# Two steps of the MLP pipeline move from the tail into slots 5 and 6 of the last attention step

## The chip, the cores and the metric

One core of one Trainium2 chip runs the whole kernel in one launch. The metric is the device time of one execution in microseconds (us), lower is better. TensorE (PE) does the matrix products, VectorE (DVE), ScalarE (ACT) and GpSimd (POOL) the rest, and SyncE (SP) issues the DMA transfers. The five instruction streams are written by hand and meet only in semaphores.

## The reference, cut to what matters

A transformer block with adaptive layer norm, for 16 batches of 256 tokens and 128 features (16 heads of 64, 4 key/value heads, MLP width 512, all float32):

```python
mod = (silu(c) @ wmod)                      # per batch: sa, ca, ga, sb, cb, gb
h = layernorm(x) * (1 + ca) + sa
x = x + ga * attention(h)                   # rotary, softmax, product with V, @ Wo + bo
h = layernorm(x) * (1 + cb) + sb
x = x + gb * (gelu(h @ bw1.T + b1) @ bw2.T + b2)   # bw: signs of w times a mean
```

## The kernel before, in words

**Attention steps.** `attention_steps` (line 155) runs one body per batch. Each body has eight slots (0 to 7), and `SLOTS` (line 60) lists by hand what each slot holds, in order: the two score products S0 and S1 of a pair of heads, the products with V (m), and "units", which are small pieces that write one of four PSUM banks `unit_ps` each: transposes of q and k, the row maxima (s), reciprocals spread over rows (bc), the output product (yT), its transpose back (zT). All engines walk the same list and each takes what it has to do; `slot_parts` (line 204) filters it. The step of batch 15 is the last one with attention; it has `attn` and `out` but no preparation of a next batch, so most units of a full step are missing in it. After it the tail (`st.tail`, ten slots, `TAIL_AT` at line 126) finishes batch 15: pair 7's product with V in slot 0, the reciprocals in slot 3, four bc units in slots 5 and 6, yT in slots 7 and 8, zT in slot 9.

**MLP steps.** The MLP runs as a software pipeline after attention, and `mlp_step_at(n)` (line 169) says what step n holds, for n from -2 to 17. On TensorE (line 1013) a step issues, in this order: the first layer of batch n (`ff1`, eight products, lines 1031 and 1032), the transpose of batch n-2's result (`store`, line 1039), the transpose of the normalised batch n+2 (`norm`, line 1046), and the second layer of batch n-1 (`ff2`, eight products, line 1054). ScalarE (line 616) makes h from the transposed batch n+1 (line 625), the gated result z of batch n-2 (line 631), and four Gelus of batch n (line 636). VectorE (line 808) normalises batch n+2 (line 696), splits h of batch n+1 into a high and a low part (lines 817 and 819), takes the statistics of batch n+3 (lines 682 to 690), and adds batch n-2 to x (line 828), whose transfer out SP issues (line 467). GpSimd (line 533) does the power -1/2 of the variance of batch n+3 (line 488). Step -2 therefore holds only the transpose of batch 0 (already normalised in batch 14's attention step), the statistics of batch 1 and their power; step -1 holds h of batch 0, the normalisation and transpose of batch 1, and the statistics of batch 2. Each of these values has one buffer (`stats`, `rstd`, `xn`, `h_t`), so each step waits for readers of the step before.

**What sets the order around the change.** Before, `mlp_steps_beside_tail` (line 175) puts steps -2 and -1 behind tail slot 0 and step s-1 behind tail slot s, so that the first MLP transpose comes after the last product with V. On TensorE step -2 waits for all exponentials (line 1015), step 0 for the last readers of the unit banks (lines 1018 to 1022). ScalarE copies the last product with V (line 657) in tail slot 1. GpSimd subtracts for split pairs of heads (1, 3, 4, 5, 7; line 515), which TensorE needs for the last two products of the pair (line 999); in slot 7 of a step that is the work for pair 7.

**Banks.** There are eight PSUM banks: `score_ps` 0 and 1, `o_ps` 0 and 1, `unit_ps` 0 to 3. The MLP's transposed input `mlp_xt_ps` lies in `score_ps[0]` and its transposed output `mlp_zt_ps` in `unit_ps[3]` (line 351); `ff1` uses `unit_ps` 0 to 2.

Of the kernel before, what the change touches and what calls it, by code (L numbers as in the profile page):

```python
# [122 lines left out]
UNIT_BANK = unit_banks()  # L123
TAIL_BANK = {u: (u[1] % 2 if u[0] == "bc" else int(u[0] == "zT")) for u in OUT_UNITS}
TAIL_SLOTS, TAIL_RECIPROCALS_AT = 10, 3
TAIL_AT = {("bc", 4): 5, ("bc", 5): 5, ("bc", 6): 6, ("bc", 7): 6, ("yT", 0): 7, ("yT", 1): 8, ("zT", 0): 9}


# [43 lines left out]
                store=n >= 2)  # L172


def mlp_steps_beside_tail(s, body):


    for n in ((-2, -1) if s == 0 else (s - 1,)):
        body(mlp_step_at(n))


def mlp_steps(body):

    for n in range(TAIL_SLOTS - 1, B + 2):
        body(mlp_step_at(n))


# [55 lines left out]

def bank(st, place):

    return TAIL_BANK[ALL_UNITS[place][1]] if st.tail else UNIT_BANK[place]


# [14 lines left out]
def adaln_layer(nc, x, wq, wkv, wo, bo, w1, b1, w2, b2, c, wmod, cos, sin, out):  # L263
    ctx = ExitStack()
    with ctx:
# [82 lines left out]

        score_ps, o_ps, unit_ps = banks("score_ps", 2), banks("o_ps", 2), banks("unit_ps", 4)

        mlp_xt_ps, mlp_zt_ps, ff2_ps = score_ps[0][:, 0:N], unit_ps[3][:, 0:N], o_ps[0][:, 0:N]
        tail_ps = [score_ps[1], o_ps[1]]

        def ff1_half(n, k):
# [118 lines left out]
        @block.gpsimd  # L473
        def _(pool):
            pool.memset(ident[:, :], 0.0).then_inc(ident_zero, 1)
            pool.memset(minus_half[:, :], -0.5).then_inc(consts_ready, 1)
            pool.wait_ge(ident_zero, 1)
            pool.affine_select(out=ident[:, :], in_=ident[:, :], compare_op=ALU.not_equal, fill=1.0,
                               base=0, pattern=[[-1, P]], channel_multiplier=1).then_inc(ident_ready, 1)
            for i in range(2):  # L480
                pool.memset(v_hi[i][:, :, :, DH:DH + 1].bitcast(F32), 1.0)
                pool.memset(v_whole[i][:, :, :, DH:DH + 1], 1.0)
                pool.memset(v_lo[i][:, :, :, DH:DH + 1].bitcast(F32), 0.0).then_inc(consts_ready, 1)

            def rsqrt(done):

                pool.wait_ge(ln_var, done)
                pool.tensor_tensor(rstd[:, :], var_eps[:, :], minus_half[:, :], ALU.pow).then_inc(ln_rstd, 1)

            pool.wait_ge(consts_ready, 5)  # L490

            def rotation(st, ch, n, part):

                k, heads = QKV_ORDER.index((ch, n)), 4 if n == 2 else 8
                total = rot_sum[k % 2][:, 0:heads, :]
                high, low = (qk_rot[:, ch, 8 * n:8 * n + heads, i, :] for i in range(2))
                if part == 0:
                    pool.wait_ge(rot_parts, st.count(6, k + 1, 1))
                    if st.number != -1 or k >= 2:
                        pool.wait_ge(rot_ready, st.count(6, k - 1, 1))  # L500
                    pool.tensor_tensor(total, rot_a[k % 2][:, 0:heads, :], rot_b[k % 2][:, 0:heads, :],  # L501
                                       ALU.add).then_inc(rot_summed, 1)
                if part == 1:
                    pool.wait_ge(rot_high, st.count(6, k + 1, 1))
                    pool.tensor_tensor(low, total, high.bitcast(F32), ALU.subtract).then_inc(rot_ready, 1)  # L505

            def step(st):
                for s in range(TAIL_SLOTS if st.tail else PAIRS):
                    for place, w in slot_order(st, s):
                        if w[0] == "rstd":  # L510
                            rsqrt(st.count(1, 1, 2))
                        if w == ("scores", 1) and s in SPLIT_PAIRS:
                            for jc in range(C):
                                pool.wait_ge(probs_ready, st.count(16, 2 * s + jc + 1))
                                pool.tensor_tensor(probs_lo[s % 2][:, jc, :, :], probs[s % 2][:, jc, :, :],  # L515
                                                   probs_hi[s % 2][:, jc, :, :].bitcast(F32),
                                                   ALU.subtract).then_inc(pool_lo_ready, 1)
                        if w[0] == "qkv":
                            rotation(st, *w[1:], 0)
                            k = QKV_ORDER.index(w[1:])  # L520
                            if not st.attn and 1 <= k <= 3:
                                rotation(st, *QKV_ORDER[k - 1], 1)
                        if w == ("scores", 1):
                            for w in rotated(st, s, False):
                                rotation(st, *w, 1)
                    for w in rotated(st, s, True):
                        if QKV_ORDER.index(w) >= 3:
                            rotation(st, *w, 1)

            rsqrt(1)  # L530
            attention_steps(pool, step)

            def mlp_step(st):
                if st.stats:
                    rsqrt(st.count(1, B + 1, 3))

            for s in range(TAIL_SLOTS):
                mlp_steps_beside_tail(s, mlp_step)
            mlp_steps(mlp_step)


        @block.scalar
        def _(act):
# [95 lines left out]
            def step(st):  # L639
                for s in range(TAIL_SLOTS if st.tail else PAIRS):  # L640
                    for place, w in slot_order(st, s):
                        if place is not None:
                            unit(st, place, w)
                        elif w[0] == "scores":

                            jc = w[1]
                            act.wait_ge(scores_full, st.count(16, 2 * s + jc + 1))
                            ins = act.activation(probs[s % 2][:, jc, :, :].rearrange("p h i -> p (h i)"),  # L648
                                                 score_ps[jc][:, :], ACT.Exp, scale=SCALE)
                            if s in SPLIT_PAIRS:  # L650
                                ins = act.activation(probs_hi[s % 2][:, jc, :, :].rearrange("p h i -> p (h i)"),  # L651
                                                     score_ps[jc][:, :], ACT.Exp, scale=SCALE)
                            ins.then_inc(probs_ready, 1)
                        elif w[0] == "un":

                            act.wait_ge(pv_done, st.count(8, s - 1))
                            act.activation(o_un[:, (s - 2) % 8, :, :].rearrange("p h i -> p (h i)"), o_ps[s % 2][0:DH + 1, :],  # L657
                                           ACT.Copy).then_inc(o_un_ready, 1)
                        if w == ("scores", 1):
                            for w in rotated(st, s, False):  # L660
                                rotation_high(st, *w)
                    for w in rotated(st, s, True):
                        rotation_high(st, *w)
                    if st.number == -1 and s == SIGNS_AT:
                        signs()
                    if st.tail:
                        mlp_steps_beside_tail(s, mlp_step)

            attention_steps(act, step)

# [4 lines left out]
        def _(dve):  # L675
# [156 lines left out]
            def step(st):  # L832
                for s in range(TAIL_SLOTS if st.tail else PAIRS):
                    for place, w in slot_order(st, s):
                        if place is not None:
                            unit(st, place, w)
                        elif w[0] == "stats":
                            if st.number == -1:
                                dve.wait_ge(x_in, 48)
                            statistics(st.count(1, 1, 2), 0 if st.number == B - 2 else st.batch(2))  # L840
                        elif w[0] == "norm":
                            normalise_tokens(st.count(1, 1, 2), 0 if st.number == B - 2 else st.batch(2))
                        elif w[0] == "recip":
                            reciprocals(st, w[1], -w[1])
                    if st.number == -1 and s == SIGNS_AT:
                        gates()
                        alphas()
                    if st.tail:
                        mlp_steps_beside_tail(s, mlp_step)

            dve.wait_ge(rope_in, 32)
            attention_steps(dve, step)
# [5 lines left out]
        def _(pe):  # L858
# [153 lines left out]

            def mlp_step(st):
                if st.number == -2:
                    pe.wait_ge(probs_ready, 2 * B * PAIRS)
                if st.number == 0:

# [39 lines left out]
            def step(st):  # L1057
# [5 lines left out]
                for s in range(TAIL_SLOTS if st.tail else PAIRS):  # L1063
# [6 lines left out]
                            product_with_v(st, s, w[1])  # L1070
                    if st.number == -1 and s == SIGNS_AT:
                        signs()
                    if st.tail:
                        mlp_steps_beside_tail(s, mlp_step)

            attention_steps(pe, step)

# [28 lines left out]
```

## Time and profile before

| | us |
|---|---|
| median of 3 runs | 713.3 (711.74 to 713.76) |
| the profiled execution, its own time | 712.71 |
| its span, first to last instruction | 710.9 |
| PE busy | 672.1 (95%) |
| ACT busy | 551.4 (78%) |
| DVE busy | 515.1 (72%) |
| POOL busy | 430.6 (61%) |

The profiled execution's time is its span and 1.8 us around it. Times inside the trace count from the start of the span. An engine's busy time is a sum over its instructions; the granted clock of TensorE is a share of 2.4 GHz (0.50 is 1.2 GHz). In a timeline a row gives the start, the length and the instruction, and in brackets how long the engine had been idle and what released it.

### The profile page before, as it was taken

To read this page: it belongs to the slowest core of one execution; us is meant where nothing else is said; L and a number is where in the kernel's file an instruction comes from. 1 tells how busy PE (TensorE), PEld (TensorE's weight loads), DVE (VectorE), ACT (ScalarE), POOL (GpSimd) and SP (SyncE) were. 2 spreads that over 40 slices of the span, in tenths; PEclk is the share of its full clock that TensorE was granted. 3 is DMA by queue.
4 is the path that set the end of the run, shared out by engine and by line. 5 is a ranking of instruction groups with operands and counts; after the bars stand their busy time and mean duration, and the time that the engine had idled before them with its cause. 6 is when DMAs were issued, how large, how long until landed. Compare 5 with 4: busy or idle time off the path is not lost.

```text
span 710.9 us, 13528 instructions
## 1 busy us (share of the span) xinstructions
PE 672.1 (95%) x3733; PEld 523.1 (74%) x3733; DVE 515.1 (72%) x1195; ACT 551.4 (78%) x1148; POOL 430.6 (61%) x397
## 2 busy tenths in 40 slices
PE   3488999999999999999999999999999999997897
PEld 3366777777878787878777777778777878666786
DVE  5556787887777777777787878777777777657673
ACT  3558887878788788878788878787887878766586
POOL 0447675867767676858576758577676768452110
PEclk9679999999999999999999999999999999998999
DMA  8011111111111111110201111111101111100111
GB/s 239 13 31 31 33 33 32 32 34 31 28 30 22 31 31 32 29 33 16 46 17 31 31 32 31 31 31 31 30 18 32 31 34 32 33 17 9 31 38 45
DMA packets 31580, 24.75 MB, mean 35 GB/s; under 512 B 16688, under 2 KB 26944, under 8 KB 31552
## 3 DMA queue, kind: packets, MB, share of 16 engines
q1 hardware_dynamic: 31552, 24.40, 16.3%
q8 instruction: 14, 0.23, 0.1%
q14 instruction: 14, 0.11, 0.1%
HBM read 4.47 MB, written 2.10 MB: 9 GB/s over the span
## 4 chain that ended last, share of the span: by engine, by line
PE 89%; DVE 3%; ACT 2%; issue 1%; POOL 1%; DMA 1%; SPq 0%; DVEq 0%; POOLq 0%
PE o_ps L999 15%; PE o_ps L989 11%; PE unit_ps L937 9%; PE score_ps L972 8%; PE score_ps L974 8%; PE unit_ps L926 8%; PE unit_ps L953 8%; PE o_ps L1054 4%; PE unit_ps L911 3%; PE unit_ps L912 3%; PE unit_ps L913 3%; PE unit_ps L947 2%; PE unit_ps L941 2%; DVE o_t L763 1%; PE unit_ps L1032 1%
## 5 line engine op out<-in xcount | busy, mean ns | idle before, releaser
L515 POOL TENSOR_TENSOR probs_lo<-probs,probs_hi 128x512 fp32r<-128x512 f32 x160 | 202.4, 1284 | 72.5 <-ACT probs_hi L651 72.5
L758 DVE TENSOR_REDUCE w_all<-unit_ps 128x2 f32<-128x512 f32 x256 | 166.0, 685 | 51.9 <-PE unit_ps L937 50.4
L501 POOL TENSOR_TENSOR rot_sum<-rot_a,rot_b 128x512 f32<-128x512 f32 (+1 forms) x96 | 104.8, 1098 | 106.7 <-DVE rot_b L750 106.5
L648 ACT ACTIVATE probs<-score_ps 128x512 f32<-128x512 f32 x256 | 150.5, 588 | 20.6 <-PE score_ps L974 18.0
L505 POOL TENSOR_TENSOR qk_rot<-rot_sum,qk_rot 128x512 fp32r<-128x512 f32 (+1 forms) x96 | 105.1, 1102 | 36.0 <-ACT qk_rot L600 36.0
L937 PEld LDWEIGHTS unit_ps<-k_hi,q_hilo 128*128 128x128 f32 x512 | 89.1, 192 | 42.8 <-issue 18.5
L937 PE MATMUL unit_ps<-k_hi,q_hilo 128*128 128x256 f32 x512 | 118.3, 319 | 2.1 <-ACT q_hilo L582 1.6
L972 PE MATMUL score_ps<-q_hilo,k_hi 128*128 128x512 f32 x256 | 113.4, 443 | 1.6 <-DMA q_him<-neg_max_t 1.6
L926 PEld LDWEIGHTS unit_ps<-ident_r,qk_rot 128*128 128x128 f32 x640 | 102.0, 194 | 16.9 <-issue 4.6
L926 PE MATMUL unit_ps<-ident_r,qk_rot 128*128 128x128 f32 x640 | 109.7, 263 | 4.5 <-POOL qk_rot L505 4.2
L763 DVE TENSOR_TENSOR o_t<-o_un,unit_ps 64x256 f32<-64x256 f32 x248 | 103.5, 417 | 5.7 <-PE unit_ps L947 1.3
L974 PE MATMUL score_ps<-q_him,k_lo 65*128 65x512 f32 x256 | 102.0, 398 | 0.0
L989 PE MATMUL o_ps<-probs,v_whole 128*65 128x512 f32 x192 | 98.1, 592 | 0.0
L651 ACT ACTIVATE probs_hi<-score_ps 128x512 fp32r<-128x512 f32 x160 | 94.1, 588 | 0.0
L582 ACT ACTIVATE q_hilo<-unit_ps 128x512 fp32r<-128x512 f32 x128 | 76.2, 596 | 8.5 <-PE unit_ps L926 8.3
L657 ACT ACTIVATE o_un<-o_ps 65x512 f32<-65x512 f32 x128 | 74.3, 581 | 1.9 <-PE o_ps L999 1.0
L748 DVE TENSOR_TENSOR rot_a<-unit_ps,cos_sb 128x512 f32<-128x512 f32 (+1 forms) x96 | 57.2, 596 | 24.0 <-PE unit_ps L941 16.8
L972 PEld LDWEIGHTS score_ps<-q_hilo,k_hi 128*128 128x128 f32 x256 | 48.8, 191 | 16.9 <-issue 9.3
L999 PE MATMUL o_ps<-probs_hi,v_hi 128*65 128x512 f32 x160 | 60.3, 395 | 0.0
L999 PE MATMUL o_ps<-probs_hi,v_lo 128*65 128x512 f32 x160 | 59.8, 411 | 0.0
L953 PE MATMUL unit_ps<-o_t,wo_sb 128*128 128x128 f32 x480 | 59.4, 277 | 0.0
L600 ACT ACTIVATE qk_rot<-rot_sum 128x512 fp32r<-128x512 f32 (+1 forms) x96 | 52.3, 561 | 8.5 <-POOL rot_sum L501 8.5
(119 smaller groups left out, 1128.7 us busy)
## 6 DMA issues: line engine op xcount, KB each, us to landing
q_him<-q_hilo SPq DMA_DIRECT2D x64, 256.0 KB
out_x<-w_all SPq DMA_DIRECT2D x16, 128.0 KB, 1.8
xa<-in_L_attn_x SPq DMA_DIRECT2D x3, 640.0 KB, 7.6
q_him<-neg_max_t SPq DMA_DIRECT2D x64, 4.0 KB
w_all<-in_L_attn_Wq SPq DMA_DIRECT2D x1, 512.0 KB, 4.4
w_sb<-in_L_ffn_w SPq DMA_DIRECT2D x2, 256.0 KB, 2.9
wo_sb<-in_L_attn_Wo SPq DMA_DIRECT2D x1, 512.0 KB, 7.8
sums<-o_un SPq DMA_DIRECT2D x32, 8.0 KB, 2.1
```

The source lines that it names most:

```text
L505: pool.tensor_tensor(low, total, high.bitcast(F32), ALU.subtract).then_inc(rot_ready, 1)
L515: pool.tensor_tensor(probs_lo[s % 2][:, jc, :, :], probs[s % 2][:, jc, :, :], probs_hi[s % 2][:, jc, :, :].bitcast(F32), ALU.subtract).the ...
L648: ins = act.activation(probs[s % 2][:, jc, :, :].rearrange("p h i -> p (h i)"), score_ps[jc][:, :], ACT.Exp, scale=SCALE)
L758: dve.tensor_reduce(neg_max[u[1] // 4][:, first:first + C], ps[:, :].rearrange("p (c j) -> p c j", c=C), AX.X, ALU.max, negate=True).then_ ...
L763: ins = dve.tensor_tensor(o_t[h * DH:h * DH + DH, u[1], :], o_un[0:DH, u[1], h, :], ps[h * DH:h * DH + DH, 0:N], ALU.mult)
L926: ins = pe.matmul(ps[:, part * P:(part + 1) * P], qk_rot[:, ch, first + h, :, :].rearrange("p t d -> p (t d)"), ident_r[:, :], start=True, ...
L937: ins = pe.matmul(ps[:, ch * N:(ch + 1) * N], q_hilo[par][:, h, ch * P:(ch + 1) * P], k_hi2[par][:, g, :], start=True, stop=True)
L953: ins = pe.matmul(ps[:, own], wo_sb[:, s, :], o_t[:, s, own], start=s == 0, stop=s == PAIRS - 1)
L972: pe.matmul(ps[:, :], k_hi2[par][:, g, js], q_hilo[par][:, hs, :].rearrange("p h i -> p (h i)"), start=True, stop=False)
L974: pe.matmul(ps[:, :], k_lo1[par][:, g, js], q_him[s // 2 % 2][:, s % 2 * 2:s % 2 * 2 + 2, :].rearrange("p h i -> p (h i)"), start=False, s ...
L989: ins = pe.matmul(o_ps[i][0:DH + 1, :], v_whole[par][:, jc, g, :], probs[i][:, jc, :, :].rearrange("p h i -> p (h i)"), start=jc == 0, sto ...
L999: ins = pe.matmul(o_ps[i][0:DH + 1, :], v[par][:, jc, g, :], p[i][:, jc, :, :].rearrange("p h i -> p (h i)"), start=part == 0, stop=part == 5)
```

## The change

On all four engines MLP step -2 stands at the end of slot 5 and step -1 at the end of slot 6 of batch 15's attention step; behind tail slot s stands MLP step s, which was s-1. The steps from 10 on follow the tail, where it was from 9 on. The transposed input goes to `unit_ps[3]` and the transposed output to `score_ps[0]`. In batch 15's step the units from slot 5 on that would use `unit_ps[3]` (zT of batch 14 and bc of pair 1) use `unit_ps[1]`. TensorE's wait for all exponentials moves to step 2, and step -2 waits for all row maxima. GpSimd's powers stand inside its walk of the slots too.

```diff
+EARLY_MLP_AT = {5: -2, 6: -1}
...
-def mlp_steps_beside_tail(s, body):
-    for n in ((-2, -1) if s == 0 else (s - 1,)):
-        body(mlp_step_at(n))
+def mlp_step_beside(st, s, body):
+    if st.number == B - 1 and s in EARLY_MLP_AT:
+        body(mlp_step_at(EARLY_MLP_AT[s]))
+    if st.tail:
+        body(mlp_step_at(s))
...
-    for n in range(TAIL_SLOTS - 1, B + 2):
+    for n in range(TAIL_SLOTS, B + 2):
...
 def bank(st, place):
+    if st.number == B - 1 and ALL_UNITS[place][0] >= min(EARLY_MLP_AT) and UNIT_BANK[place] == 3:
+        return 1
     return TAIL_BANK[ALL_UNITS[place][1]] if st.tail else UNIT_BANK[place]
...
-        mlp_xt_ps, mlp_zt_ps, ff2_ps = score_ps[0][:, 0:N], unit_ps[3][:, 0:N], o_ps[0][:, 0:N]
+        mlp_xt_ps, mlp_zt_ps, ff2_ps = unit_ps[3][:, 0:N], score_ps[0][:, 0:N], o_ps[0][:, 0:N]
...
                 if st.number == -2:
+                    pe.wait_ge(max_ready, 16 * B)
+                if st.number == 2:
                     pe.wait_ge(probs_ready, 2 * B * PAIRS)
...
-                    if st.tail:
-                        mlp_steps_beside_tail(s, mlp_step)
+                    mlp_step_beside(st, s, mlp_step)
```

The last edit stands in the slot loops of ACT, DVE and PE; POOL's slot loop gains the same call, and its own loop over the tail's slots behind the attention steps is gone.

## Rows read from the trace of the kernel before

**Rows 1.** The page: granted clock of TensorE in 40 slices of the span

```profile
PEclk9679999999999999999999999999999999998999
```

**Rows 2.** Busy time by stretch: stretch, its length, PE, PEld, DVE, ACT, POOL, clock, DMA

```profile
640.00:650.00 10.00, 5.94 (x28) 4.24 (x27) 6.98 (x33) 6.10 (x11) 2.35 (x4) 0.76 0.01 1
650.00:660.00 10.00, 10.00 (x59) 9.01 (x58) 6.96 (x33) 7.81 (x17) 2.07 (x3) 0.90 0.11 29
```

**Rows 3.** The chain that ended last, around the hand-over to the MLP

```profile
641.84 0.71 POOL rstd L488
642.65 0.60 DVE xn L696 x2
...
643.49 0.43 DVE h_lo L819
...
650.06 2.76 PE o_ps L1054 x8
...
654.19 1.73 PE o_ps L1054 x8
...
657.13 0.22 PE score_ps L1046 x2
657.35 1.73 PE o_ps L1054 x8
```

**Rows 4.** Timeline of PE: last product with V, the MLP's first transposes and first layer

```profile
639.96 0.81 PE L999 MATMUL o_ps<-probs_lo,v_hi 128*65 128x512 f32 x2
...
643.31 0.44 PE L1046 MATMUL score_ps<-ident,xn 128*128 128x128 f32 x2 [2.32 <-DVE xn L696]
...
646.34 0.69 PE L1046 MATMUL score_ps<-ident,xn 128*128 128x128 f32 x2 [1.13 <-DVE xn L696]
...
661.65 0.44 PE L1046 MATMUL score_ps<-ident,xn 128*128 128x128 f32 x2 [1.18 <-DVE xn L696]
```

**Rows 5.** Timeline of DVE around slots 5 to 7 of batch 15 and behind them

```profile
631.16 1.20 DVE L780 TENSOR_TENSOR recip_lo<-recip,recip_hi 128x16 fp32r<-128x16 f32 x1
635.41 0.42 DVE L768 TENSOR_TENSOR xa<-unit_ps,xa 128x256 f32<-128x256 f32 x1 [3.05 <-PE unit_ps L958]
637.16 3.60 DVE L763 TENSOR_TENSOR o_t<-o_un,unit_ps 64x256 f32<-64x256 f32 x8 [1.33 <-PE unit_ps L947]
640.79 0.48 DVE L682 BATCH_NORM_STATS2 stats<-xa 128x6 f32<-128x128 f32 x2
```

**Rows 6.** Timeline of POOL in the same stretch

```profile
631.06 2.51 POOL L515 TENSOR_TENSOR probs_lo<-probs,probs_hi 128x512 fp32r<-128x512 f32 x2 [3.50 <-ACT probs_hi L651]
637.75 2.52 POOL L515 TENSOR_TENSOR probs_lo<-probs,probs_hi 128x512 fp32r<-128x512 f32 x2 [4.17 <-ACT probs_hi L651]
```

**Rows 7.** The chain again, slot 6 of batch 15 and slot 7's scores

```profile
635.37 0.70 PE o_ps L999 x3
636.07 0.23 PE score_ps L972
```

**Rows 8.** Timeline of ACT behind the last exponentials

```profile
638.03 0.61 ACT L651 ACTIVATE probs_hi<-score_ps 128x512 fp32r<-128x512 f32 x1
...
641.49 0.58 ACT L657 ACTIVATE o_un<-o_ps 65x512 f32<-65x512 f32 x1
644.03 0.56 ACT L625 ACTIVATE h_t<-score_ps,mod 128x256 f32<-128x256 f32 x1 [1.97 <-DVE h_lo L819]
644.62 1.28 ACT L636 ACT_TABLE_LOAD   x1
645.91 1.93 ACT L636 ACTIVATE probs<-unit_ps,b_sb,alpha 128x256 f32<-128x256 f32 x4
```

**Rows 9.** Busy time by stretch: where the clock fell, and the kernel's start

```profile
645.00:646.00 1.00, 0.21 (x2) 0.01 (x1) 0.32 (x2) 0.99 (x2) 0.57 (x1) 0.59 0.00 0
...
20.00:22.00 2.00, 0.00 (x0) 0.00 (x0) 1.96 (x8) 0.32 (x2) 1.86 (x3) 0.64 0.00 0
...
32.00:34.00 2.00, 2.00 (x9) 1.71 (x8) 0.01 (x1) 1.08 (x2) 0.00 (x0) 0.50 0.00 0
```

More of the change, by code:

```diff
@@ L528, in step @@
                             rotation(st, *w, 1)
-            rsqrt(1)
-            attention_steps(pool, step)
+                    mlp_step_beside(st, s, mlp_step)
             def mlp_step(st):
@@ L535, in mlp_step @@
                     rsqrt(st.count(1, B + 1, 3))
-            for s in range(TAIL_SLOTS):
-                mlp_steps_beside_tail(s, mlp_step)
+            rsqrt(1)
+            attention_steps(pool, step)
             mlp_steps(mlp_step)
@@ L665, in step @@
                         signs()
-                    if st.tail:
-                        mlp_steps_beside_tail(s, mlp_step)
+                    mlp_step_beside(st, s, mlp_step)
             attention_steps(act, step)
@@ L847, in step @@
                         alphas()
-                    if st.tail:
-                        mlp_steps_beside_tail(s, mlp_step)
+                    mlp_step_beside(st, s, mlp_step)
             dve.wait_ge(rope_in, 32)
@@ L1072, in step @@
                         signs()
-                    if st.tail:
-                        mlp_steps_beside_tail(s, mlp_step)
+                    mlp_step_beside(st, s, mlp_step)
             attention_steps(pe, step)
```

## The prediction

> **What bounds the kernel now.** I read the page first: TensorE is busy in 95% of the span, and its clock is full except at the start and in the slices around 640 to 660 us [rows 1]. The busy time by stretch then gives the hand-over from attention to the MLP: of 640 to 650 TensorE works 5.94 us, at a mean clock of 0.76, and of 650 to 660 all of it at 0.90 [rows 2]. The two together are 2.4 + 1.0 = 3.4 us of full clock missing, or 6.8 us spent at 1.2 GHz. The chain of waits says what was waited for: from 640.8 to 649 it runs through the layer norm on DVE and POOL, not through TensorE [rows 3], and TensorE's own timeline shows the idle times before its transposes, 2.32 and 1.13 us [rows 4]. From the first second-layer product on, the chain is TensorE's: two of them start at 654.19 and 657.35, a period of 3.16 us, of which 1.73 are the eight products and 0.22 each pair of transposes; 1.43 - 2 x 0.22 = 0.99 are the first layer [rows 3]. So the start of the pipeline is bound by one loop of statistics, power, normalise, split, and the rest by TensorE.
>
> I take two anchors: the last product with V ends at 639.96 + 0.81 = 640.77 [rows 4], and the second layer of MLP batch 1 starts at 654.19 [rows 3]. Of the 13.4 us between them, only the work of steps -2 to 2 is needed on TensorE: five pairs of input transposes and one of output, three first layers, one second layer, 6 x 0.22 + 3 x 0.99 + 1.73 = 6.0 us. The change can gain at most the 7.4 us left over plus the 0.44 us of the two transposes that go elsewhere.
>
> **What the two moved steps cost in slots 5 to 7.** Nothing is added or removed; each instruction moves. No DMA belongs to steps -2 and -1; SP's queue is touched only where it waits.
>
> *Step -2, slot 5.* TensorE gets one pair of transposes, 0.22. Its waits (normalised batch 0, all maxima) are long met. DVE takes the statistics behind `recip_lo`, which ends at 632.36 [rows 5], and then waited until 635.41 anyway: hidden. The power follows POOL's two subtractions, which end at 633.57 [rows 6], and is done before 635. If that cover were gone it would cost 0.71.
>
> *Step -1, slot 6, TensorE.* The transpose waits for DVE, and behind it on TensorE's queue stand the scores of slot 7. DVE adds batch 14 to x at 635.41 for 0.42 [rows 5]; 0.22 later that is 636.05. Normalising takes 0.60 [rows 3], so 636.65. TensorE would be free at 636.07 [rows 7] + 0.22 = 636.29: it waits 0.36, and after a wait the pair takes 0.44 [rows 4]. Slot 7's first score starts at 637.1 in place of 636.07: **1.0 us late**.
>
> *Step -1, POOL.* The power of batch 2 stands ahead of slot 7's subtractions. DVE's split and statistics end the step: split to 636.65 + 0.67 = 637.3 (normalise and split take 643.92 - 642.65 = 1.27 [rows 3]), statistics until 1.05 later at 638.35 (640.79 to the power's start at 641.84 [rows 3, 5]), power 0.71, 639.05. The subtractions then take 2.52 [rows 6] and end at 641.57 where they ended at 640.27: **1.3 us late**, of which 1.0 is TensorE's own delay. The last product with V ended 0.50 behind them, so now at **642.07**.
>
> *Step -1, DVE.* The eight multiplications for bc 0 to 3 (3.60 us from 637.16 [rows 5]) wait for DVE until 638.35 and end at 641.95. Step 0's first layer needs them (line 1021): no later than the V product. ScalarE's h of batch 0 (0.56) lies before the copy of pair 5 and is hidden.
>
> Not shown is how these small DVE operations fare beside POOL. The low bound is the transposes alone, 0.44 in all; the high bound lets one DVE operation wait as `recip_lo` does, which took 1.20 us while POOL subtracted [rows 5, 6] though it handles 16 columns only: 1.3 + 1.0 = 2.3. I take 1.3, since POOL has nothing to subtract between 633.57 and 638.7, when step -1 runs.
>
> **The hand-over after the change.** First layer of batch 0 at once: 642.07 to 643.05, transpose to 643.3 (DVE normalised batch 2 at 641.95 to 642.55, split batch 1 by 643.2). First layer of batch 1 from 643.3; its second half waits for two Gelus. The table load (1.28, before Gelu [rows 8]) now follows ScalarE's h of batch 1, 640.3 to 640.8, and lies beside the V product, so Gelu runs from 643.1 to 645.0. The first layer of batch 1 ends at 644.6.
>
> Then a new wait: ScalarE's queue has Gelu of batch 0, then the copy of pair 7 (0.58 [rows 8], 0.5 of it in line), then h of batch 2, ready at 646.05. TensorE's next transpose waits for it (line 1044), an idle 1.4 us. Then 0.3 + 1.73, second layer of batch 0 to 648.1, first layer of batch 2 to 649.05, output transpose 649.3. DVE meanwhile: split from 646.05 to 646.7, statistics and power 1.86 (640.79 to 642.65 [rows 3, 5]) to 648.6, normalise 0.60 to 649.2. Input transpose, and the second layer of batch 1 starts at **649.5** in place of 654.19: 4.7 us sooner. Some six hand-overs between engines of 0.03 to 0.05 us are not in this; I take **4.5**.
>
> **Behind it** TensorE sets the pace again at 3.16 and nothing shortens. The four bc units and yT still come, one MLP step later each by number, with the same stall (1.18 us for bc in slot 5 [rows 4]). The last sums of pair 7 leave about 3.5 us later (copy at 645.0, was 641.49 [rows 8]); their reciprocals stand in tail slot 3, at about 651, hidden. SP issues the spread of these reciprocals ahead of the first store; that store waits about 1 us and has a buffer to spare. The banks that change places cost nothing: the exponentials that guard `score_ps[0]` are long over at step 2.
>
> 712.71 - 4.5 = **708.2**. This is against the profiled execution; the median of the runs shown, 713.3, is 0.6 higher.
>
> **The rivals.**
>
> *The clock falls again (0.18).* Before, it fell at 645.4 (clock 0.59 in that microsecond [rows 9]) after the idle 2.32 and 1.13 us, and 6.8 us at 1.2 GHz followed. Afterwards the longest idle is 1.4 us, and the 1.18 us of slot 5 left the clock full [rows 1, 4]. But first layers and transposes leave TensorE half idle for 4 us. If it falls at 646, up to 6.8 us of bound work run at half speed: 3.4 lost, **711.6**; half as long, 709.9.
>
> *The copy of pair 7 behind Gelu (0.04).* The trace shows h (Identity) behind the table load without another load, never a copy. If the copy needs the old table, two loads of 1.28 [rows 8] stand ahead of the Gelus of batch 1: 2.5 us, **710.7**. The Trainium skill ("ScalarE: Activation LUTs", section "Table sets: the hidden batching unit") says copy is in every set, which speaks against this; the section "What ACT_TABLE_LOAD costs" prices a switch at 2.66 us, by which this would be an estimated 5.3 and the gain gone. The trace shows no such drain: Gelu starts 0.01 us behind its load [rows 8].
>
> *DVE against POOL (0.08).* `recip_lo`'s 1.20 us [rows 5] for each of two DVE operations of step -1: 2 us more, **710.2**. The Trainium skill ("SBUF — State Buffer", section "SBUF: two separate sides") has the pair of ports locked for a whole instruction; by that a subtraction already begun holds DVE for at most its 1.26 us.
>
> *Slower (0.04).* The new waits in slots 6 and 7 (0.36 on the transpose, about 0.5 on the subtraction) already bring the clock down before the hand-over, and it stays down as at the start, where 1.2 GHz held from 20.6 to about 34 us although TensorE was fully busy from 32 on [rows 9]. Of 13.5 us bound by TensorE half is lost, 6.8: 712.71 - 4.5 + 6.8 = **715.0**. It decides from 9 us at 1.2 GHz on. Against it: busy slices of attention hold the full clock through all idle times of that size [rows 1].
>
> **How the numbers follow.** The forecast has 0.66. About 0.3% (2.1 us) is what a measurement of this kernel can tell from no change. Faster by more: the forecast, both middle rivals mostly, half of the clock's: 0.84. Within: 0.12, mostly a long fall of the clock. Slower: 0.04. The range starts at 706.4 (0.9 less for the moved waits, 0.9 less of idle behind Gelu) and goes to 711.4, near the long fall of the clock.
>
> **What would show it.** Right: first MLP transposes near 633.4 and 636.7; slot 7's scores near 637.1; POOL's power at 638.3 ahead of the subtractions; last V product ending near 642.1; one idle of 1.4 us on TensorE near 645 behind h of batch 2; clock 1.00 from 640 to 660; second layer of batch 1 at 649.5; two table loads in all. Wrong: a clock below 0.9 there, a third table load, a V product later than 643, or a period above 3.2 us.

## The result and the profile after

The changed kernel takes 709.03 us (median of six runs, 708.2 to 710.3) against 712.49 for the kernel before: a ratio of 0.9953 with a 95% interval of 0.9939 to 0.9966, about 3.3 us. Timed again on another occasion, five runs gave 708.39 against 712.70, a ratio of 0.9937 (0.9922 to 0.9952), about 4.5 us. The forecast was 708.2 in a range of 706.4 to 711.4. The profiled execution took 708.89 us with a span of 707.1, 3.8 below the span before. Two executions of the last experiment (e13) took 750.85 and 1091.33 us, at a mean granted clock of 0.846 and 0.562, and count in no ratio.

Busy time of the changed kernel by stretch, with the columns of [rows 2]:

```profile
640.00:650.00 10.00, 8.07 (x47) 6.10 (x46) 7.12 (x29) 8.26 (x16) 3.37 (x4) 1.00 0.01 1
650.00:660.00 10.00, 9.84 (x65) 8.94 (x62) 8.29 (x38) 8.88 (x19) 2.07 (x3) 1.00 0.16 42
```

TensorE works 8.07 of the ten microseconds behind 640 in place of 5.94, and the clock stays at 1.00 in place of 0.76 and 0.90 [rows 2].

The chain that ended last in the changed kernel, through slots 6 and 7 and the hand-over:

```profile
636.58 0.60 DVE xn L699 x2
...
638.81 0.69 POOL rstd L493
639.50 2.50 POOL probs_lo L520 x2
642.04 0.44 PE o_ps L1001
642.49 0.24 issue
642.72 0.36 PE unit_ps L1035
...
644.38 1.47 ACT probs L640 x3
645.85 0.47 ACT o_un L661
646.32 0.46 ACT h_t L629
...
647.32 1.73 PE o_ps L1058 x8
...
650.44 1.73 PE o_ps L1058 x8
```

Behind the last product with V no loop of statistics, power and normalise is left on the chain, where the kernel before has three in a row, from 640.79 to 649.32 (the first in [rows 3]). One stands in slot 6 instead, beside TensorE's attention work: normalise of batch 1 and power of batch 2 (lines 699 and 493), directly ahead of slot 7's subtractions (line 520), as the prediction had it. The other wait that it named is there too: ScalarE's queue of Gelus, copy of pair 7 and h of batch 2 (lines 640, 661, 629), ahead of TensorE's transpose. One step of this chain misleads: the 0.24 us of "issue" between the V product and the first layer hide a wait for DVE, as e5 below shows.

TensorE's timeline, with the idle times that are left:

```profile
637.23 0.44 PE L1050 MATMUL unit_ps<-ident,xn 128*128 128x128 f32 x2 [0.33 <-DVE xn L699]
...
641.57 0.92 PE L1001 MATMUL o_ps<-probs_lo,v_hi 128*65 128x512 f32 x2
...
644.99 0.38 PE L1035 MATMUL unit_ps<-h_hi,s1t 128*128 128x256 f32 x1 [0.42 <-ACT probs L640]
...
646.91 0.41 PE L1050 MATMUL unit_ps<-ident,xn 128*128 128x128 f32 x2 [1.19 <-ACT h_t L629]
...
661.02 0.44 PE L1050 MATMUL unit_ps<-ident,xn 128*128 128x128 f32 x2 [1.18 <-DVE xn L699]
```

The last row is bc's stall (bc are the reciprocals spread over rows), 1.18 us as in [rows 4].

**A ruler.** The start of the kernel differs from one execution to the next, so positions from the start of the span do not compare well. I measure from TensorE's last transpose of maxima, in slot 4 of batch 15, which is ahead of everything that changed. The two rows are of the kernel before and of the changed one:

```profile
627.25 0.30 PE L941 MATMUL unit_ps<-ident,w_all 128*128 128x128 f32 x1 [0.97 <-DVE w_all L758]
```

```profile
627.85 0.30 PE L943 MATMUL unit_ps<-ident,w_all 128*128 128x128 f32 x1 [0.97 <-DVE w_all L761]
```

Fourteen profiled executions, with all experiments, put it between 626.82 and 628.32 us. From there, by TensorE's timeline (in which a product starts up to 0.2 us sooner than in the chain, and its end is modelled, so that in e8 the last V product seems to end behind the start of the first layer):

| from the last transpose of maxima, us | it stands at | last V product ends | first layer of batch 0 | second layer of batch 1 | span |
|---|---|---|---|---|---|
| before | 627.25 | 13.52 | 16.81 | 26.78 | 710.9 |
| changed | 627.85 | 14.64 | 14.87 | 22.43 | 707.1 |
| changed, again | 627.17 | 14.68 | 14.92 | 22.50 | 706.5 |
| e1, only step -2 early | 627.23 | 13.75 | 15.18 | 25.52 | 709.6 |
| e2, twelve idle products in before | 628.32 | 13.50 | 16.80 | 27.08 | 712.3 |
| e12, seventeen idle products in before | 627.13 | 13.52 | 16.82 | 25.51 | 709.5 |
| e3, copy ahead of the Gelus | 627.52 | 14.65 | 14.88 | 22.47 | 706.8 |
| e4, copy and h ahead | 627.50 | 14.63 | 14.84 | 23.41 | 707.8 |
| e9, as e3 with an early table load | 626.82 | 14.63 | 14.86 | 21.95 | 705.6 |
| e11, as e4 with an early table load | 627.95 | 14.63 | 14.87 | 22.01 | 706.8 |
| e5, waits behind slot 7's scores | 627.09 | 13.77 | 14.64 | 22.18 | 706.1 |
| e6, steps in slots 4 and 5 | 627.81 | 14.65 | 15.00 | 22.58 | 707.2 |
| e8, steps in slots 6 and 7 | 627.31 | 17.68 | 17.48 | 25.16 | 709.3 |
| e13, e5 and e9 together | 627.37 | 13.77 | 14.63 | 21.69 | 705.9 |

The experiments have their short names here and are explained in the next section. The two executions of the changed kernel agree within 0.07 us in every column but the first and the span; of each other kernel there is one trace.

The gain between the ruler and the second layer of batch 1 is 26.78 - 22.43 = 4.35 us. Behind it nothing changed: span less ruler less second layer is 56.9 before and 56.8 in the changed kernel. The 3.8 us between the two spans is 4.35 less the 0.6 by which the profiled execution happened to start later.

### The profile page after: what moved, and what is told of

Same layout as the page of the kernel before. It is cut to its first block, busy times and chain, and to the rows that moved or that the text cites. A ratio compares the mean times of both kernels' runs of the same rounds, so it can differ in the third digit from the quotient of the medians.

```text
span 707.1 us, 13528 instructions
## 1 busy us (share of the span) xinstructions
PE 670.1 (95%) x3733; PEld 521.9 (74%) x3733; DVE 514.5 (73%) x1195; ACT 552.0 (78%) x1148; POOL 430.5 (61%) x397
## 4 chain that ended last, share of the span: by engine, by line
PE 89%; ACT 3%; DVE 3%; POOL 2%; issue 2%; DMA 1%; SPq 0%; POOLq 0%; DVEq 0%
PE o_ps L1001 15%; PE o_ps L991 11%; PE unit_ps L939 9%; PE score_ps L974 9%; PE score_ps L976 8%; PE unit_ps L928 8%; PE unit_ps L955 8%; PE o_ps L1058 4%; PE unit_ps L913 3%; PE unit_ps L914 3%; PE unit_ps L915 3%; PE unit_ps L949 2%; PE unit_ps L943 2%; PE unit_ps L1035 1%; PE unit_ps L1036 1%
## 5 line engine op out<-in xcount | busy, mean ns | idle before, releaser
L751 DVE TENSOR_TENSOR rot_a<-unit_ps,cos_sb 128x512 f32<-128x512 f32 (+1 forms) x96 | 57.3, 597 | 24.2 <-PE unit_ps L943 17.1
```

## The experiments

All but two are single profiled executions, read with the ruler; the kernels differ from the changed one by the edit shown unless it says "before".

### Which step brings what, and the clock's share

Step -1 is put back behind tail slot 0, step -2 stays in slot 5:

```diff
-EARLY_MLP_AT = {5: -2, 6: -1}
+EARLY_MLP_AT = {5: -2}
...
+    if st.tail and s == 0:
+        body(mlp_step_at(-1))
     if st.tail:
         body(mlp_step_at(s))
```

> Only step -2 stands early (slot 5); step -1 goes back behind tail slot 0, ahead of step 0. I measure on the trace from TensorE's last transpose of maxima (slot 4 of batch 15) to the start of the second layer of MLP batch 1: 26.9 us before, 22.6 after the change. Loop theory (the gain is the loops of statistics, power and normalise that attention now hides, less what waits in slots 6 and 7): one loop of 3.0 is hidden, the waits of step -1 in slots 6 and 7 (1.3) are gone, the second loop is exposed again: last V product 0.2 later than before, distance 24.2, and up to 25.3 if the clock falls in the gap. Rival (step -1 brings nothing net, its waits in attention eat its loop): distance 22.6 to 22.9, as after the change.

Measured 25.52 by the timeline. The expectation counts by the chain (26.9 before, 22.6 after), where this run has 652.92 - 627.23 = 25.69: 0.4 beyond the top of what the loop theory gave with a falling clock, and far from the rival's 22.9. TensorE's timeline of this run, then the row of DVE that the first transpose waits for:

```profile
641.66 0.44 PE L1052 MATMUL unit_ps<-ident,xn 128*128 128x128 f32 x2 [0.68 <-DVE xn L701]
...
644.69 0.69 PE L1052 MATMUL unit_ps<-ident,xn 128*128 128x128 f32 x2 [1.09 <-DVE xn L701]
...
648.20 3.34 PE L1060 MATMUL o_ps<-probs,w_all 128*128 128x256 f32 x8
```

```profile
641.00 0.60 DVE L701 TENSOR_SCALAR xn<-xa,mean_var,rstd 128x128 f32<-128x128 f32 x2
```

One loop is exposed again (the two transposes are 3.03 apart) and the clock falls: the eight products of the second layer take 3.34. So step -2 alone brings 1.26 us and step -1 another 3.09, although it is step -1 that delays the V product. With step -1 early too, the clock stays at 1.00.

The expectation's reason for its 24.2 was off: it took the whole loop of 3.0 us as hidden by step -2. Only the statistics and the power of batch 1 are hidden, 1.86 us (640.79 to 642.65 in the kernel before [rows 3, 5]). The normalisation of batch 1 starts at 641.00 - 627.23 = 13.77 on the ruler where it started at 642.65 - 627.25 = 15.40, and the first layer comes 1.63 sooner (15.18 against 16.81). A second layer that lies wholly at 1.2 GHz (3.34 against 2.96 before) takes 0.4 of this back.

The clock alone, in the kernel **before**, with products whose results nobody reads, four behind the first layer of batch 0 and eight behind step -2's transposes:

```diff
+            def filler(n):
+                for _ in range(n):
+                    pe.matmul(score_ps[1][:, :], ident_r[:, :], s1t[:, :, :].rearrange("p k f -> p (k f)"), start=True, stop=True)
...
+                    if st.number == 0:
+                        filler(4)
...
+                    if st.number == -2:
+                        filler(8)
```

> The kernel before, with twelve products on TensorE whose results nobody reads: eight (128x512) behind step -2's transposes and four behind the first layer of batch 0, in the idle time that was there. Clock theory (a good part of the 4.4 us was that the clock no longer falls): the clock stays at 1.00 through 640 to 660 us, the first second layer takes 1.73 in place of 2.76, and the distance from the last transpose of maxima to the second layer of batch 1 falls from 26.9 to 25.6, 1.3 of the 4.4 us. Loop theory alone: the loops on DVE and POOL do not change, so the second layer of batch 0 starts within 0.3 us of where it did, relative to the last V product (9.3 us behind it). If the clock falls all the same, or falls later, the distance stays at 26.9 or grows.

A miss: the distance grew to 27.08. The clock fell all the same, only later, so that it hit more of the second layer. Busy time of this run by stretch:

```profile
648.00:650.00 2.00, 1.19 (x8) 1.01 (x8) 1.05 (x8) 1.99 (x5) 0.69 (x1) 1.00 0.00 0
650.00:652.00 2.00, 1.58 (x5) 1.41 (x6) 1.89 (x11) 1.76 (x4) 0.01 (x1) 0.57 0.00 0
652.00:654.00 2.00, 2.00 (x7) 1.61 (x6) 1.59 (x8) 0.00 (x0) 0.68 (x1) 0.57 0.05 4
```

The gap behind the first layer of batch 1 (1.08 us) had been left open. Filling it too, with one more product behind step -1's transposes:

```diff
-                    if st.number == -2:
-                        filler(8)
+                    if st.number in (-2, -1):
+                        filler(8 if st.number == -2 else 1)
...
-                    if st.number == 0:
+                    if st.number in (0, 1):
                         filler(4)
```

> The kernel before with seventeen products that nobody reads: eight behind step -2's transposes, one behind step -1's, four each behind the first layers of batches 0 and 1. With twelve the clock fell all the same, 4 us later (0.57 in 650 to 654), and the distance grew from 26.8 to 27.1. Clock theory: now the clock stays at 1.00, the first second layer takes 1.73, and the second layer of batch 1 starts at 25.7 in place of 26.8: the clock's share in the 4.4 us is 1.1. If it falls again, its share stays unmeasured by this and only the rows (2.76 against 1.73) speak for it.

Measured 25.51, with the clock at 1.00 in both stretches of [rows 2] and the same first-layer start (16.82). Its transpose of batch 3 and second layer of batch 0, the latter with the 1.89 us of a timeline that it has at full clock in every later step too (the slow one of [rows 3] is the chain's 2.76 against 1.73):

```profile
649.26 0.44 PE L1052 MATMUL score_ps<-ident,xn 128*128 128x128 f32 x2 [0.20 <-DVE xn L696]
649.53 1.89 PE L1062 MATMUL o_ps<-probs,w_all 128*128 128x256 f32 x8
```

So 26.78 - 25.51 = 1.27 of the 4.35 us are the clock, shown by a kernel in which only the clock differs on the path (one execution of each). The other 3.08 are the loops, less what came in their place.

### The new wait on ScalarE's queue

The copy of pair 7 is taken out of tail slot 1 and put ahead of the Gelus of batch 0:

```diff
             def mlp_step(st):
...
+                if st.number == 0:
+                    act.wait_ge(pv_done, B * PAIRS)
+                    act.activation(o_un[:, 7, :, :].rearrange("p h i -> p (h i)"), o_ps[1][0:DH + 1, :],
+                                   ACT.Copy).then_inc(o_un_ready, 1)
                 if st.ff1:
                     act.wait_ge(ff1_done, st.count(1, 1))
```

> The changed kernel, with ScalarE's copy of the last V product (pair 7) ahead of the four Gelus of batch 0 in place of behind them. Theory (the idle 1.2 us before TensorE's transpose of batch 3 is ScalarE's queue: Gelus, copy, h of batch 2): the copy lies in the time in which ScalarE waits for the first layer, so h of batch 2 comes 0.47 sooner, the idle falls from 1.19 to about 0.7 and the distance from 22.6 to 22.1. Rival (the transpose waits for DVE's normalised batch 3 anyway): idle and distance unchanged within 0.1; by the rows of the changed kernel that value is ready at 646.0, 0.9 before the transpose, which speaks against it.

Measured 22.47, nothing gained, and yet not for the rival's reason: the idle before the transpose did fall, to 0.72. ScalarE's timeline of this run, and then of the changed kernel:

```profile
642.22 0.59 ACT L639 ACTIVATE o_un<-o_ps 65x512 f32<-65x512 f32 x1 [0.76 <-PE o_ps L1007]
642.83 1.28 ACT L644 ACT_TABLE_LOAD   x1
644.12 1.93 ACT L644 ACTIVATE probs<-unit_ps,b_sb,alpha 128x256 f32<-128x256 f32 x4
```

```profile
641.22 0.55 ACT L629 ACTIVATE h_t<-unit_ps,mod 128x256 f32<-128x256 f32 x1
641.79 1.28 ACT L640 ACT_TABLE_LOAD   x1
643.92 1.93 ACT L640 ACTIVATE probs<-unit_ps,b_sb,alpha 128x256 f32<-128x256 f32 x4 [0.84 <-PE unit_ps L1036]
645.73 0.59 ACT L661 ACTIVATE o_un<-o_ps 65x512 f32<-65x512 f32 x1
```

The load of the Gelu table stands in the queue just ahead of the first Gelu. In the changed kernel it runs while ScalarE waits anyway (0.84 us are left over). With the copy ahead of it, it starts only when the last V product is done, and the Gelus begin 0.53 us later on the ruler (16.60 against 16.07): what the copy gave, the load took. TensorE waits 0.91 us for the Gelus inside batch 1's first layer where it waited 0.42.

With h of batch 2 ahead of the Gelus as well, behind the copy (step 1 then leaves it out; `transposed_h` is the ACTIVATE of line 629 of the changed kernel with its waits):

```diff
+                    transposed_h(mlp_step_at(1))
```

> As the run before, and h of batch 2 as well ahead of the Gelus of batch 0. Theory (ScalarE's queue sets the restart): h comes at about 644.5 in place of 646.8, the Gelus 0.5 later than they were, the transpose then waits for DVE's normalised batch 3 (646.0), the second layer of batch 0 for the last Gelu (646.3): distance 21.8, 0.8 less than after the change. Rival (the Gelus, now later, hold the second half of batch 1's first layer and the second layer, and take back what h brings): distance 22.4 to 22.8.

Measured 23.41, worse by 1.0: the load is now behind h, the Gelus begin at 18.16, and TensorE's first layer of batch 1 waits 2.51 us for them. Both runs point at the load, so I tested it by itself: a Gelu of one column stands ahead of the copy, so that the load is pulled in front of it.

```diff
+                    act.activation(act_scratch[:, :], b2_sb[:, :], ACT.Gelu)
                     act.wait_ge(pv_done, B * PAIRS)
```

> Like the run with the copy of pair 7 ahead of the Gelus, which left the distance as it was (22.5): there the table load moved with the Gelus behind the copy and ended 0.57 us after the first layer of batch 0 was ready. Here a Gelu of one column stands ahead of the copy, so that the load comes where it was. Theory (ScalarE's queue sets the restart, and the table load ate what the copy gave): Gelus of batch 0 begin with the first layer's end again, h of batch 2 is 0.47 sooner, TensorE's idle before the transpose of batch 3 falls to 0.7 with no longer wait in batch 1's first layer, distance 21.9 to 22.0. Rival (something else holds it at 22.5): no change.

Measured 21.95, as forecast: 0.48 less than the changed kernel. ScalarE's timeline:

```profile
640.75 1.28 ACT L639 ACT_TABLE_LOAD   x1
642.04 0.20 ACT L639 ACTIVATE act_scratch<-b_sb 128x1 f32<-128x1 f32 x1
642.15 0.58 ACT L641 ACTIVATE o_un<-o_ps 65x512 f32<-65x512 f32 x1
642.90 1.93 ACT L646 ACTIVATE probs<-unit_ps,b_sb,alpha 128x256 f32<-128x256 f32 x4 [0.17 <-PE unit_ps L1044]
644.71 0.58 ACT L630 ACTIVATE h_t<-unit_ps,mod 128x256 f32<-128x256 f32 x1
```

The same early Gelu with h of batch 2 ahead of the Gelus:

> Like the run with the copy and h of batch 2 ahead of the Gelus of batch 0 (distance 23.4, 1.0 worse), with the table load in its old place. There the load stood behind h and the Gelus began at 18.2 in place of 16.1. Theory (the load was the harm, not the order): the Gelus begin at about 16.5 (h takes 0.45 behind a transpose that ends at 16.1), the second half of batch 1's first layer waits 0.4 longer than in the changed kernel, the transpose of batch 3 no longer waits for h, and the second layer of batch 1 starts at 21.9, as with the copy alone. Rival (the Gelus 0.4 later are the path from there on): 22.3 to 22.5.

Measured 22.01: the order is no better than the copy alone, since TensorE's idle moves from the transpose (0.72) to the second half of batch 1's first layer (1.09). The load was 1.4 of e4's distance.

### The waits in slots 6 and 7

TensorE's transpose of batch 1 goes behind slot 7's scores, POOL's power of batch 2 behind slot 7's subtractions (the first hunk is TensorE's, the second POOL's; slot 6 then issues neither):

```diff
                             scores(st, s, w[1])
+                            if st.number == B - 1 and (s, w[1]) == (7, 1):
+                                mlp_step(mlp_step_at(-1))
...
+                    if st.number == B - 1 and s == 7:
+                        mlp_step(mlp_step_at(-1))
```

> The changed kernel with two instructions of step -1 later in their queues: TensorE's transpose of batch 1 behind slot 7's scores in place of ahead of them, GpSimd's power of batch 2 behind slot 7's two subtractions. Distances are from TensorE's last transpose of maxima, as before. Theory (the last V product is 1.3 us late, 14.64 us against 13.4, because the transpose waits for DVE and holds the scores, and the power holds the subtractions): the V product ends at about 13.8. But DVE's eight multiplications end where they did (14.5), and the first layer of batch 0 waits for them: it starts at 14.6 to 14.9 and the second layer of batch 1 gains at most 0.3 on 22.4. Rival (TensorE's lateness alone sets the start): the first layer starts at 14.0 and the second layer of batch 1 at 21.7.

The V product ends at 13.77, 0.9 sooner, and TensorE then waits for DVE. Its timeline, DVE's eight multiplications (`o_t`) of this run, and those of the changed kernel:

```profile
640.24 0.62 PE L1004 MATMUL o_ps<-probs_lo,v_hi 128*65 128x512 f32 x2
641.73 0.36 PE L1038 MATMUL unit_ps<-h_hi,s1t 128*128 128x256 f32 x1 [0.86 <-DVE o_t L769]
```

```profile
637.87 3.50 DVE L769 TENSOR_TENSOR o_t<-o_un,unit_ps 64x256 f32<-64x256 f32 x8
```

```profile
638.77 3.60 DVE L766 TENSOR_TENSOR o_t<-o_un,unit_ps 64x256 f32<-64x256 f32 x8
```

The first layer starts at 14.64 (0.23 sooner), the second layer of batch 1 at 22.18 (0.25 sooner). The multiplications end at 14.28 on the ruler in e5 and at 14.52 in the changed kernel, 0.24 sooner, and that is the gain; the 0.9 us of the V product gave nothing. In all eight traces in which DVE has its part of step -1 in slot 6 (both of the changed kernel, e3, e4, e5, e9, e11, e13), and in e6 below, the first layer starts 0.35 to 0.37 us behind the end of the multiplications, while its distance to the end of the V product runs from 0.21 to 0.87. So DVE sets this hand-over in the changed kernel too, although its profile names no engine there. Step 0 has two more semaphore waits on TensorE behind the one for these multiplications; whether they make up the 0.35 us was not tested.

Both steps one slot earlier, where DVE looks idle:

```diff
-EARLY_MLP_AT = {5: -2, 6: -1}
+EARLY_MLP_AT = {4: -2, 5: -1}
```

> The changed kernel with step -2 in slot 4 and step -1 in slot 5. Theory: DVE is idle before slot 5's reciprocals and again before slot 6's addition, so step -1 no longer pushes its eight multiplications, and GpSimd's power lies before slot 7's subtractions are due. If DVE's normalising is held by GpSimd's subtraction as recip_lo is, TensorE waits up to 0.9 us at the end of slot 5; still the last V product ends at 13.9 in place of 14.6, the first layer of batch 0 starts at 14.1 in place of 14.9 and the second layer of batch 1 at 21.7 in place of 22.4. Rival (the hold by GpSimd is larger, since three DVE operations of step -1 now fall into its 2.5 us): V product at 14.6 or later, nothing gained.

Nothing gained (22.58). DVE's timeline, then ScalarE's:

```profile
631.71 0.18 DVE L783 TENSOR_TENSOR recip_lo<-recip,recip_hi 128x16 fp32r<-128x16 f32 x1
631.80 2.64 DVE L699 TENSOR_SCALAR xn<-xa,mean_var,rstd 128x128 f32<-128x128 f32 x2
634.68 0.29 DVE L820 CAST h_hi<-h_t 128x256 fp32r<-128x256 f32 x1 [0.24 <-ACT h_t L629]
```

```profile
633.62 0.56 ACT L597 ACTIVATE z_sb<-unit_ps,ga_bo,mod 128x256 f32<-128x256 f32 x1 [0.88 <-PE unit_ps L955]
634.09 0.56 ACT L629 ACTIVATE h_t<-unit_ps,mod 128x256 f32<-128x256 f32 x1
```

Normalising takes 2.64 us in place of 0.60, beside POOL's two subtractions (631.84 to 634.36): each of its two instructions takes 1.33 or 1.39 us, each subtraction 1.27 or 1.29. `recip_lo`, which had started 0.13 us ahead of them, takes 0.18 and not 1.2. The Trainium skill ("SBUF — State Buffer", section "SBUF: two separate sides") describes a lock of a pair of ports that holds the other engine for a whole instruction; the lengths agree. It gives the lock to whoever starts first; the rows do not settle that, since the first normalising instruction is recorded 0.04 us ahead of the subtraction and was held all the same.

This hold was not what TensorE waited for last. Its 0.51 us at the end of slot 5 ended with h of batch 0 (634.65), which stands on ScalarE behind z of batch 14; the normalised batch 1 was there at 634.44. That the expectation of this run had not seen. TensorE came to slot 7's scores at 9.79 on the ruler (8.66 before, 9.58 in the changed kernel), so the multiplications in slot 7 and the V product were no sooner either.

Both steps one slot later:

```diff
-EARLY_MLP_AT = {5: -2, 6: -1}
+EARLY_MLP_AT = {6: -2, 7: -1}
```

> The changed kernel with step -2 in slot 6 and step -1 in slot 7. Theory (what stands behind a waiting instruction on its queue decides): step -1's transpose waits on TensorE for DVE, which has the eight multiplications of slot 7 ahead of it, and behind it stand the six products of pair 7. TensorE idles 2.3 us, the last V product ends at 16.2 in place of 14.6, the first layer of batch 0 starts at 16.3, the second layer of batch 1 at 24.0 in place of 22.4: 1.6 of the change's 4.4 us lost. Rival (those products would wait for something else anyway, and only the loop counts): the second layer of batch 1 at 22.4 to 22.9. If the clock falls, up to 1.3 more.

```profile
641.74 0.69 PE L1050 MATMUL unit_ps<-ident,xn 128*128 128x128 f32 x2 [2.26 <-DVE xn L699]
642.09 1.20 PE L1001 MATMUL o_ps<-probs_hi,v_hi 128*65 128x512 f32 x2
643.09 1.05 PE L1001 MATMUL o_ps<-probs_hi,v_lo 128*65 128x512 f32 x2
643.94 1.05 PE L1001 MATMUL o_ps<-probs_lo,v_hi 128*65 128x512 f32 x2
```

The idle is the 2.3 us that were expected, and the clock fell with it (0.50 in 642 to 644), so the six V products behind the wait took twice their time. Distance 25.16, 2.7 of the 4.35 us given back: 1.6 by the wait and 1.1 by the clock, an estimate that takes the expected 24.0 as the line between them.

### Both gains together

e5 and e9 in one kernel, timed in five rounds, beside the changed kernel:

> The changed kernel with both orders that gained: the copy of pair 7 ahead of the Gelus with the table load in its old place (alone 0.48 us on the trace), and step -1's transpose and power behind slot 7's scores and subtractions (alone 0.25). Theory (they lie one behind the other on the path, the first before the first layer of batch 0, the second behind it): last V product at 13.8, first layer at 14.6, second layer of batch 1 at 21.7 from the last transpose of maxima, in place of 22.4; time 0.7 us below the changed kernel and 5.1 below the kernel before, ratio 0.993. Rival (they share slack, since h of batch 2 then waits for something else): 21.9 to 22.0.

> The changed kernel as it is, timed on the same chip as the run before. By the trace the change gains 4.35 us from slot 4 of batch 15 on: ratio 0.9939 to the kernel before. If part of that is lost elsewhere (the six timed executions gave 0.9953, 3.3 us), the ratio stays near 0.995 and the trace must show the missing microsecond ahead of slot 4 or behind the second layer of batch 1; if the start of the kernel only varies from one execution to the next, the last transpose of maxima falls between 626.8 and 628.3 us from the start of the span here too.

On the trace the second layer of batch 1 starts at 21.69, as forecast, 0.8 sooner than in the changed kernel's trace of the same occasion (22.50). Ratios to the kernel before: 0.9931 (0.9913 to 0.9949) for both edits, 0.9937 (0.9922 to 0.9952) for the changed kernel. The profiled executions took 707.76 and 708.39 us. The timed runs cannot tell the two versions apart; the trace can. The changed kernel's own ratio agrees with its trace, (712.7 - 4.35)/712.7 = 0.9939, so the lower gain of the first timing (3.3 us) needs no lost microsecond: its interval reaches to 0.9939, and its profiled execution started 0.6 us late.

## Why the prediction was right

**What bounded the kernel.** Right: the start of the pipeline was bound by loops on DVE and POOL, and e1 shows one of them coming back whole (3.03 us between transposes).

**Cost of the moved steps.** Taken at 1.3 us for the last V product, measured 14.64 - 13.52 = 1.12. The wait on TensorE was put at 0.36 and was 0.33. POOL's power stood ahead of the subtractions, as worked out; they follow it at once. But this was not the cost that counted. The prediction let the first layer start with the end of the V product and took DVE's multiplications as ending no later. They do end first, by 0.12 us, yet the first layer follows them and not the V product (e5). What step -1 costs at the hand-over is therefore the lateness of the multiplications, 14.52 - 13.51 = 1.01 us, and the 0.35 behind them. The cover in slot 5 held: statistics 0.47 us as elsewhere, and only the addition of epsilon was stretched (0.53) by POOL's subtraction. The rival of DVE against POOL did not happen where step -1 stands. One slot earlier (e6) the hold was there and lengthened the two instructions by 2.04 us together, its price in the prediction, though h of batch 0 kept TensorE waiting 0.2 us longer still.

**The hand-over.** From the ruler of the kernel before, the walk put the first layer at 642.07 - 627.25 = 14.8 (measured 14.87) and the second layer of batch 1 at 649.5, 4.7 us sooner by the chain. That the first figure is so close is luck in part: the V product came 0.2 us sooner than worked out, and the first layer 0.23 us behind it by the path through DVE, where the walk had nothing. Measured by the chain it is 26.94 before (654.19 - 627.25) and 22.59 after (650.44 - 627.85): 4.35. The 4.5 taken was right within 0.2; its path up to the first layer was not the one that counts, the path behind it was. The idle before the transpose of batch 3, put at 1.4, was 1.19, with 0.42 ahead of it in the first layer.

**The clock.** The rival at 0.18 did not come up: 1.00 throughout. e12 gives what it was worth before, 1.27 us, which the prediction's two anchors contained without naming it; the slow second layer in [rows 3] (2.76 against 1.73) is most of it. Two readings of the rival were off. By [rows 9] (0.59 is 0.18 us at full clock in that microsecond) the clock before fell at 645.2, just where TensorE's first layer ends, so ahead of the idle of 1.13 us and not behind it. And its price of 3.4 us for 6.8 us at 1.2 GHz stands for work bound by TensorE all along: 6.8 us of it cost 1.27 before, and the fall in e8, 3.4 us long, about 1.1.

**The table.** The copy behind Gelu needs no third load: 645.73, right behind the Gelus. The Trainium skill ("ScalarE: Activation LUTs", section "Table sets: the hidden batching unit") had said so, and this trace agrees. Gelu starts 0.01 us behind its load wherever it has no input to wait for (before, e1, e3, e4, e9), so a switch costs 1.28 us here. The section "What ACT_TABLE_LOAD costs" of the same page of the Trainium skill has 2.66, and the traces decide.

**Behind it.** Right: 56.8 us against 56.9, the same stall of 1.18, and the banks that changed places cost nothing that this distance shows.

## What to carry to other kernels

When a pipeline starts behind a dense stage and its first steps are bound by a loop between small engines, move those steps under the dense stage, but place each where nothing dense stands behind its wait on any queue: one slot too late cost 2.7 of 4.35 us, one slot too early gained nothing. After such a move read every queue at the hand-over again: the new bounds were DVE's multiplications ahead of the first layer and an order on ScalarE behind it. Where a chain says only "issue", compare across runs which distance stays the same: that is what found the wait for DVE. A table load is an instruction with a place of its own in that order; moving work ahead of the first user moves the load too, unless a tiny user of the table goes first. And where effects are smaller than the spread of executions, measure from a point in the trace just ahead of the change.

## What was not expected of the hardware

**Idle length alone does not say whether the clock falls.** In e4 TensorE was idle for 2.51 us and kept 2.4 GHz; in e8 an idle of 2.26 us sent it to 1.2 GHz. In e2 it fell in an idle of 1.08, near 650.3; of 648 to 650, which hold the first part of this idle, TensorE was busy for 1.19. Busy time by stretch, first of e4, then of e8:

```profile
644.00:646.00 2.00, 0.23 (x2) 0.02 (x1) 1.09 (x5) 1.97 (x3) 0.69 (x1) 1.00 0.03 4
646.00:648.00 2.00, 1.26 (x8) 1.05 (x9) 1.12 (x7) 2.00 (x6) 0.69 (x1) 1.00 0.00 0
```

```profile
640.00:642.00 2.00, 0.26 (x1) 0.26 (x2) 1.89 (x7) 0.00 (x1) 0.54 (x1) 0.93 0.00 0
642.00:644.00 2.00, 2.00 (x7) 1.21 (x7) 1.16 (x7) 1.46 (x2) 0.69 (x1) 0.50 0.00 0
```

What decides between these cases was not settled here; each is a single execution.

**A Gelu table serves Copy and Identity, and its load has no tail**: in e9 both run behind it without another load, and the first user starts 0.01 us behind it.

**The start of this kernel moves by 1.5 us** between executions (626.8 to 628.3 at the ruler), a third of the effect studied.
